# Loading a 512x512 adjacency in two 512 KB transfers instead of four of 256 KB

### What does this kernel compute?

```python
h = relu(layernorm(x)); x = x + (adj @ h) @ W.T + b          # first block, adj is 512x512
h = relu(layernorm(x))                                       # second block: gated graph network
for _ in range(3):
    a = adj @ h                                              # used as a_in and as a_out
    z = sigmoid(lin(cat(a, a), w3) + lin(h, u3))
    r = sigmoid(lin(cat(a, a), w4) + lin(h, u3))
    v = tanh(lin(cat(a, a), w5) + lin(r * h, u5))
    h = (1 - z) * h + z * v
x = x + h                                                    # x is 16 x 512 x 256, float32
```

### Which lines change?

The host lays the adjacency out so that two tiles lie side by side in each partition. Each of two transfers then carries two tiles, 4 KB in a row per partition. There is one semaphore for a pair of tiles; TensorE's wait before the six transposes stays on the first of these. The order of all instructions on every engine is the same, and two issues fewer stand in SyncE's.

```diff
-        adj_loaded = [sem(f"adj_loaded{k}") for k in range(T)]
+        adj_loaded = [sem(f"adj_loaded{b}") for b in range(J)]
...
-            def load_adj(k):
-                sp.dma_start(adj_raw[:, k, :], adj_t[k]).then_inc(adj_loaded[k], 16)
+            def load_adj(b):
+                sp.dma_start(adj_raw[:, half(b), :], adj_t[b]).then_inc(adj_loaded[b], 16)
...
-            for k in range(T):
-                load_adj(k)
+            for b in range(J):
+                load_adj(b)
...
             def split_adj(k):
-                act.wait_ge(adj_loaded[k], 16)
+                act.wait_ge(adj_loaded[k // HALF], 16)
...
-        "adj_t": np.asarray(adj).reshape(4, P // 4, T, P, T).transpose(4, 3, 0, 2, 1).reshape(T, P, N),
+        "adj_t": np.asarray(adj).reshape(4, P // 4, T, P, J, T // J).transpose(4, 3, 5, 0, 2, 1).reshape(J, P, T // J, N),
```

### What does the profiler show before the change?

One profiled execution on the slowest core, in us unless ns is written; L12 is line 12 of the kernel. 1 busy time (PEld: TensorE's weight loads), 2 busy tenths in 40 slices (PEclk: granted clock), 3 DMA queues, 4 the chain that ended last, 5 costly groups with the idle time before them and its releaser, 6 DMA issues.

```text
span 151.8 us, 2570 instructions; the slowest of 8 cores (151.2 to 151.8 us)
## 1 busy us (share of the span) xinstructions
PE 143.0 (94%) x662; PEld 116.4 (77%) x662; DVE 109.8 (72%) x229; ACT 76.5 (50%) x138; POOL 32.2 (21%) x52
## 2 busy tenths in 40 slices
PE   4879899999988999999999999999999999999990
PEld 5757889888766788878887888788878888888980
DVE  0877989989789796977758959179492594463884
ACT  3373336565584762854347634457344393133731
POOL 1209959539320022000500003100022000000000
PEclk9999999999999999999999999999999999999999
DMA  4889200910431003210121100311003210030003
GB/s 126 185 264 328 103 4 3 114 23 2 78 86 41 9 9 87 52 52 13 40 69 49 45 13 25 78 47 52 9 4 86 52 52 17 0 140 0 0 4 138
DMA packets 10078, 9.48 MB, mean 62 GB/s; under 512 B 2320, under 2 KB 7312, under 8 KB 10064
## 3 DMA queue, kind: packets, MB, share of 16 engines
q1 hardware_dynamic: 8992, 7.88, 18.3%
q0 software_dynamic: 1072, 1.44, 5.8%
HBM read 4.59 MB, written 1.05 MB: 37 GB/s over the span
## 4 chain that ended last, share of the span: by engine, by line
PE 80%; DMA 8%; issue 3%; ACT 2%; DVE 2%; POOL 1%; SPq 1%; DVEq 0%; ACTq 0%; POOLq 0%
PE ps_a L359 24%; PE ps_z L369 7%; PE ps_z L368 6%; PE ps_z L370 6%; PE ps_v L368 6%; PE ps_v L369 6%; PE ps_v L370 6%; DMA staging<-adj_t 5%; PE ps_r L359 4%; PE ps_r L369 3%; PE ps_r L368 3%; PE ps_r L370 3%; DMA w_sum<-gate_weights 3%; PE ps_z L383 2%; PE ps_v L383 2%
## 5 line engine op out<-in xcount | busy, mean ns | idle before, releaser
L339 POOL DMA_DIRECT2D staging<-staging x16 | 7.9, 499 | 64.3 <-DVE staging L793 64.3
L584 ACT ACTIVATE a_hi<-ps_a 128x512 fp32r<-128x512 f32 x14 | 8.2, 596 | 17.8 <-PE ps_a L359 17.8
L359 PE MATMUL ps_a<-adj_hi,nat_hi 128*128 128x512 f32 x56 | 16.1, 400 | 0.9 <-ACT adj_hi L556 0.8
L754 DVE TENSOR_TENSOR a_lo<-ps_a,a_hi 128x512 fp32r<-128x512 f32 x14 | 9.5, 687 | 9.3 <-ACT a_hi L584 9.3
L359 PE MATMUL ps_a<-adj_lo,nat_hi 128*128 128x512 f32 x56 | 15.7, 399 | 0.0
L359 PE MATMUL ps_a<-adj_hi,nat_lo 128*128 128x512 f32 x56 | 15.5, 396 | 0.0
L821 DVE TENSOR_TENSOR r<-ps_r,hu 128x512 f32<-128x512 f32 x12 | 8.2, 687 | 8.5 <-PE ps_r L370 8.5
L623 ACT ACTIVATE r<-r,gate_bias 128x512 f32<-128x512 f32 x12 | 8.4, 721 | 11.5 <-DVE r L821 11.5
L845 DVE TENSOR_TENSOR v<-v,z 128x512 f32<-128x512 f32 x10 | 6.9, 692 | 9.0 <-ACT v L649 8.8
L359 PEld LDWEIGHTS ps_a<-adj_hi,nat_hi 128*128 128x128 f32 x56 | 10.3, 188 | 4.0 <-issue 1.7
L649 ACT ACTIVATE v<-ps_v,gate_bias 128x512 f32<-128x512 f32 x10 | 6.9, 688 | 11.4 <-PE ps_v L370 11.4
(11 more groups left out here) (109 smaller groups left out, 343.0 us busy)
## 6 DMA issues: line engine op xcount, KB each, us to landing
staging<-staging SPq DMA_DIRECT2D x60, 32.0 KB, 1.9
xs<-x SPq DMA_DIRECT2D x4, 256.0 KB, 5.3
staging<-adj_t SPq DMA_DIRECT2D x4, 256.0 KB, 7.5
outs<-xs SPq DMA_DIRECT2D x32, 32.0 KB, 1.9
w_sum<-gate_weights SPq DMA_DIRECT2D x3, 256.0 KB, 8.8
w_sum<-gate_weights POOLq DMA_DIRECT2D x3, 256.0 KB, 4.4
staging<-staging POOLq DMA_DIRECT2D x20, 32.0 KB, 1.8
w_sum<-u_weights SPq DMA_DIRECT2D x2, 256.0 KB, 8.6
```

The costliest lines, as they stand in the source:

```text
L339: pool.dma_start(landed_square(e, (e + 2) % G), state_square(e, (e + 2) % G)).then_inc(opposite_moved[c], 16)
L359: return pe.matmul(mix_bank[q][j][:], rows[s][:, k, tile(j)], columns[:, k, :], start=start, stop=stop, skip_group_check=True)
L584: act.activation(to, sums, ACT.Copy).then_inc(a_hi_ready, 1)
L754: dve.tensor_tensor(to, sums, high.bitcast(F32), ALU.subtract).then_inc(a_lo_ready, 1)
```

### What were the times without the change?

| what | value |
|---|---|
| time, median of 3 runs | 155.17 us (153.03 to 155.33) |
| the profiled execution: time / span | 153.41 us / 151.8 us |
| TensorE busy | 143.0 us, 94% of the span |
| VectorE, ScalarE, GpSimd busy | 109.8, 76.5, 32.2 us |
| chain that ended last | PE 80%, DMA 8%, issue 3% |
| staging<-adj_t loads | 4 of 256 KB, median 7.5 us from issue to landing |
| granted TensorE clock, 8 cores | 0.995 to 1.000 |

### What was predicted before the run?

The prediction took the adjacency loads to bound the first 15 us. Pair in at 9.5 us plus 6.4 us ends the first mix at 15.9 us, 1.2 us later: 155.17 + 1.2, about 156.4 us, range 154.0 to 159.4.

### What happened to the run time?

New time over old: 1.0144, so slower.

The change took 155.50 us (median of 4 runs, 154.80 to 157.05) beside 154.10 us for the kernel before. The ratio is 1.0144 (95% interval 1.0100 to 1.0188): 2.2 us slower, within 2%. It compares only the executions outside the chip's slower state, and so is not the quotient of the two medians, 1.009. Measured a second time, beside other runs of the kernel before, it was 1.0088 (1.0052 to 1.0124), 1.4 us.

What follows compares the result with a forecast made beforehand.

Steps and rivals of the forecast that it cites:

- The loads bound the start, and a shift of the first mix stays in the total: First 15 us: adjacency loads bound the kernel, then TensorE leads nearly to the end, so the mix's shift stays.
- The pair is in at about 9.5 us: Load of the first two tiles: in at about 9.5 us, a little before tile 1 was at 9.83 us.
- The later start costs 1.2 us, and nothing later can give much of it back: First mix: ends 6.4 us after the pair lands, at 15.9 us instead of 14.69 us; little is regained later.
- The clock as the strongest way to a slower end, 2.7 us more, about 159.5 us: TensorE idle 6.64 to 9.5 us: clock halves, slowing transposes and half the first mix; slower by over 2% chance 0.24.
- Two issues fewer and longer runs buy little: Adjacency loads: DMA engines already 92% busy, so fewer SyncE issues buy little and 4 KB runs only per-packet savings.

### Why was the prediction right in direction and range, and where it missed?

The prediction was 156.4 us, from 155.17 us plus 1.2 us, within 2%, in a range of 154.0 to 159.4 us. The median was 155.5 us. Measured as a ratio, the change cost 1.44% (2.2 us), and 0.88% (1.4 us) when measured again.

**The main cause of the slowdown is TensorE's clock.** TensorE had transposes of the identity to bridge the time until tile 0. With the pair it stood still for longer ahead of the mix, 1.3 to 2.6 us on the eight cores of the profiled execution, and on five of the eight the granted clock fell to 0.5 (1.2 GHz) for part of the mix; on each of them 1.7 us of full clock were lacking. The time is that of the slowest of eight cores, so it is enough that a few fall. The number that shows it: with 8 more transposes ahead of the wait, and loads and waits as in the change, the kernel took 1.003 times the time before (0.9986 to 1.0073), not 1.014 or 1.009. With four transfers as before and only the waits made for pairs it took 1.0063 (1.0022 to 1.0104); with the 8 transposes added to that, 0.9997 (0.9968 to 1.0026). Over the four profiled executions that take pairs after 24 transposes (the change twice, the one with runs of 2 KB, the one with four transfers), from the start of the six transposes to the end of the mix it took 7.8 to 8.1 us on the 16 cores whose clock fell and 6.6 to 6.7 us on 15 of the 16 others (7.05 us on one that waited for the second pair). Cores with a lowered mean clock ended on average 1.2 to 1.5 us after the others; some of these had also had their pair later. The Trainium skill, "TensorE: Matmul & The Clock Gate", "What's actually happening", says it so: "the default state is throttled, and activity releases the throttle". The traces here agree: 0.50 came after TensorE had stood still for 1.89 us, and with the standstill shortened by work, to 0 to 1.9 us, all cores kept 1.00.

Step by step:

- *The loads bound the start, and a shift of the first mix stays in the total.* Right. On the slowest core, core 2, the mix ended 1.95 us later and the span grew by 1.6 us.
- *The pair is in at about 9.5 us.* This is the term that was mis-sized most. It was 8.85 us on core 2 and about 8.6 us on average. The 9.83 us for tile 1, from which it was estimated, was that of one core, the slowest; on the seven others ScalarE began adj_hi 1 at 9.0 to 9.3 us, with no wait for its load.
- *The later start costs 1.2 us, and nothing later can give much of it back.* Too much. From the landing to the end of the mix the forecast had 6.4 us; at full clock it took 6.2 us (core 1: in at 8.53, end at 14.78 us). The size held, but not the path: the forecast ran it through ScalarE's adj_hi and nat_hi, and the chain runs through TensorE's six transposes and the mix, without a gap. With core 2's landing at 8.85 us these 6.2 us give an end at 15.1 us, 0.4 us later than the 14.69 us before; the other 1.5 us or so of its 1.95 us are the fallen clock. And something was given back later. With pairs, four transfers and the clock kept up, the mix began 0.8 us later on average and ended 0.4 us later, as TensorE had paused inside it before (0.85 us on core 2, 0.2 us on five others); the next mix began 0.1 us later, as on two cores the projection had waited 0.6 us for GpSimd's w_lo. That kernel took 0.9997 times the time before. The change with the clock kept up took 1.0029, 0.45 us, at most 1.1 us by its interval.
- *The clock as the strongest way to a slower end, 2.7 us more, about 159.5 us.* The mechanism was the right one and belonged in the sum, at about half of its price: it fell on five cores of eight, and it cost those 1.2 to 1.6 us. On core 2 the six transposes still ran at full clock (0.85 us), and some eight of 24 matmuls were slow; on the cores where the transposes were slow as well (1.1 to 1.5 us) the mix was at full clock again the sooner. The arithmetic was loose too: 0.85 us for the transposes and 2.7 us for twelve matmuls are 3.5 us, not 2.7 us, and neither makes 159.5 us of 156.4 us; and the 4.00 us that were divided by 18 stand in a row of 16 matmuls.
- *Two issues fewer and longer runs buy little.* Right: with runs of 2 KB in the same two transfers the kernel took 1.0123 (1.0089 to 1.0157), between the change's two results. The issues were not tried by themselves; no load was in earlier for them.

That the total came near the forecast is in part luck. Two misses offset each other: a start priced at 1.2 us that cost 0.45 us, and a clock priced at nothing that cost 0.9 to 1.8 us (0.88% and 1.44%, less 0.29%; 1.4 us between the two kernels with two transfers that were measured beside the same runs of before, 1.0123 and 1.0029). And the forecast started from a median of 155.17 us of the kernel before, which a fourth run brought to 154.10 us: the time came out under the forecast while the loss came out over it.

What stays open: with the clock kept up, two transfers took 1.0029 and four 0.9997. The intervals overlap, though the mean span of a core (151.61 us against 150.94, and 151.01 against 150.96) speaks for some 0.6 us. In the average core the 8 transposes brought little with two transfers: the mean span fell from 151.80 us (runs of 2 KB) to 151.61 us, while that of the slowest core fell by 1 us. About 0.2 us of it is a later landing of the first pair: adj_hi 0 started at 8.36 to 8.66 us on average in the four profiled executions with two transfers, at 8.19 and 8.31 us in the two with four. In the two profiled executions with the clock kept up the difference at the start of the second mix is these 0.2 us (18.46 and 18.29 us); the rest arose after it and was not isolated. Nor is the clock all of it in the change: one core of its profiled execution kept 1.00 and still ended at 153.3 us, 0.1 us short of the slowest, after it had waited 0.24 us for the second pair inside the mix and 0.78 us for GpSimd's w_lo in the projection. The Trainium skill, "DMA: Bandwidth & Descriptors", "Rules for kernel authors", advises to coalesce many small transfers into one large one, and says that under 64 KB mostly overhead is paid. No run here has the adjacency in transfers that small. From 256 KB to 512 KB the coalescing brought neither an earlier landing nor a shorter time.

### What carries over to other kernels?

When a change makes an engine wait longer at one place, price two things: what that engine would have waited for later anyway, and, for TensorE, whether its clock survives the standstill. Filler work that bridges a wait is sized for that wait; move the landing by 1 us and the filler has to grow with it. With eight cores take the landing times from all of them, and look at how many show a lowered clock, since the slowest one sets the time.

### What did the runs show of the hardware?

- A standstill of about 2 us can bring TensorE to 1.2 GHz. In the execution of the change the clock fell on the cores with 1.89, 1.96, 2.49, 2.58 and 2.64 us and not on those with 1.30, 1.41 and 1.49 us. Over all four profiled executions with pairs and 24 transposes it fell on the 16 cores that had stood still for 1.89 to 2.67 us and on none of the 16 with 0.56 to 1.83 us. The standstill alone does not decide it: with tiles in pairs and 32 transposes a core kept 1.00 after 1.94 us.
- The fall cost the same wherever it began. On each of these 16 cores the windows of 1 us lack 1.7 us of full clock in all.
- The fall can come after the work has started again. Core 2 of the change ran the six transposes and the first two matmuls at full clock, from 8.98 to 10.2 us, and fell then (0.61 in the window from 10 us, 0.50 in the next).
- A granted clock of 1.00 in the first microseconds says little. The table of the 24 transposes of core 1 of the change (duration min/median/max) has all of them slow, while the windows read 1.00; on core 2 the fastest took 273 ns:

```profile
L493 PE MATMUL ps_v<-ident x24: 421/421/447, 1.9 to 6.8; 128*128 128x128 f32 x24
```

```profile
L493 PE MATMUL ps_v<-ident x24: 273/422/448, 1.9 to 6.8; 128*128 128x128 f32 x24
```

  Six such transposes took 273 ns each (median) on core 1 behind the wait, where the matmuls ran at full clock, and 418 ns on core 3, whose window from 8 us reads 0.53. So the durations tell that the engine was still at the low clock in the first microseconds.
- Cores of one execution differ by more than the change moved: the pair came in at 8.2 to 9.0 us in the first profile of the change and at 7.6 to 9.3 us in the second.
